# Splitting expert weights tile by tile in a mixture-of-experts vision block (one Trainium2 core)

## The chip, the cores and the metric

One core of a Trainium2 chip runs the whole kernel. The metric is the device time of one execution in microseconds; three runs are shown with their median. Durations inside the kernel come from one further execution that was profiled.

The engines are called TensorE (PE, with PEld for its weight loads), VectorE (DVE), ScalarE (ACT), GpSimd (POOL) and SyncE (SP, whose queue is SPq). Each works its own queue in order. They meet at semaphores.

## The reference

64 images of 3 x 64 x 64 become 1024 tokens of 256 features; then one layer of attention inside each image (16 tokens, 16 heads) and one feed-forward layer with experts:

```
h = patches @ W.T + b + pos_emb                        # 1024 x 256
h = h + attention(layernorm(h))                        # causal, 16 tokens of an image
x = layernorm(h)
scores = softmax(x @ gate_w.T)                         # 8 experts
idx = top2(scores + gate_bias)
for e in range(8):
    y += gate_e * ((silu(x @ w1[e].T) * (x @ w3[e].T)) @ w2[e].T)
z = (silu(x @ sw1.T) * (x @ sw3.T)) @ sw2.T            # shared experts
out = h + y + z
```

## The kernel before, in words

The 1024 tokens are eight tiles of 128 (`TILES`). Each engine's program is a list of stages run by a `slot(c)` for c from -4 to 9; a stage is called for tile c plus or minus some offset, so that in one slot the tiles are at different stages. The order inside an engine's slot is written out by hand. On VectorE (lines 655 to 679) slot c begins with `attended(c)` and `norm_ffn(c - 1)` and ends with `embedded(c + 4)`. On ScalarE (474 to 491) the latent's copy `latent_copy(c + 2)` comes after `key_blocks_b(c + 1)`. On SyncE slot c is `ffn_rows(c - 1)`, which stores normalised rows once `norm_ffn(c - 1)` is done, then `values_in(c + 1)`, eight small DMAs that fetch the values laid out by head, and `expert_weights(c)`, which loads the three matrices of expert c. `attend(c)` on TensorE waits for `values_in(c)`.

**The shared experts** go through `shared_up(g)`, `shared_t(g)` (transposes) and `shared_down(g)` on TensorE, `shared(g)` on VectorE and ScalarE, `shared_T(g)` (a copy) on ScalarE and `shared_add(g)` on VectorE, for token tile g. Tiles 0 to 5 are placed in the last slots and beside the routing, tiles 6 and 7 (`LATE` = 6) after the experts. `shared_banks(g)` names two PSUM banks, one for the transposes and one for the down product. For g = 2 to 5 the first is bank 4 or 6, the second always bank 5, so `shared_down(g)` has to wait until `shared_add(g - 1)` has read it (line 1056).

**Routing** (VectorE, 719 to 801) ranks the experts of each token, counts the rows of each expert, gives each row a slot, and writes one-hot tiles `lane1` and `what`. From these, 32 matmuls (line 1091) make a table of token numbers, gates and destination rows. The rows of an expert fill whole tiles of 128 slots. There are 23 such tiles (`SLOT_TILES`); `ce` is the number of tiles of an expert, a comparison of its row count with `C_THR` = 0, 128, 256, ... Tiles are in order of the experts. The expert of each tile is put in `ti`, and TensorE loads these 23 numbers into registers (`expert_numbers`, four loads), after `shared_down(5)`.

**The expert products** take fp32 operands as two fp32r parts, high and low: x W = x_h W_h + x_h W_l + x_l W_h. So the weights of all 8 experts are split first. `weight_blocks()` lists twelve blocks of 128 x 1024: eight of w1 and w3 (`we13`, one expert each) and four of w2 (`we2`, two experts each). ScalarE casts the high part (`high_part`, line 514), VectorE subtracts it from the weights for the low part (line 806). ScalarE does all twelve after the exponential of routing, between the stages of shared tiles 3 to 5. VectorE does all twelve after `shared(5)`, with `shared_add(4)` after the second, and ahead of the first tile. TensorE waits for `w_low` = 12 ahead of the first product.

**The high parts lie in memory that attention used** (`blk`: its third 0 holds key blocks `kx`, 1 the values `vn`, 2 the fetched values `vx`). The low parts are written over the loaded weights.

**The tile loop** on TensorE is `up(j + 1)` (6 matmuls of 512 columns), `gathered(j + 3)` (2 transposes of gathered rows), `hidden(j)` (2 transposes), `down(j - 1)` (6 matmuls of 256). GpSimd gathers rows by indirect DMA and scatters results, ScalarE and VectorE make the hidden layer. VectorE's turn for tile j is `hidden(j + 1)`, `gathered_low(j + 3)` and the low part of `ehT`. At the end SyncE fetches the scattered rows, and VectorE and TensorE add them.

Of the kernel before, what the change touches and what calls it, by code (L numbers as in the profile page):

```python
# [30 lines left out]
F32 = mybir.dt.float32  # L31
# [6 lines left out]
P = 128  # L38
# [3 lines left out]
D = 256  # L42
# [68 lines left out]
def build(nc, xp, w_emb, w_qd, w_kv, w_o, w_gs, w_s2, w_e13, w_e2, rows, consts, out):  # L111
    ctx = ExitStack()
    with ctx:
# [70 lines left out]
        with ExitStack() as first:  # L184
# [8 lines left out]
            th, hsT = ([sb_first(f"{n}{u}", [P, SINTER]) for u in (0, 1)] for n in ("th", "hsT"))  # L193


        we13h, we2h, we13l, we2l = (sb(n, [P, E, w], F32R) for n, w in (
            ("we13h", KD * 2 * INTER), ("we2h", KI * D), ("we13l", KD * 2 * INTER), ("we2l", KI * D)))
        xgT, ehT = ([sb(f"{n}{u}", [P, 2, D], F32R) for u in (0, 1)] for n in ("xgT", "ehT"))
        kx = [blk[:, 0, u].rearrange("p (a h k) -> p a h k", a=NB, h=HPH) for u in (0, 1)]
        vx = [blk[:, 2, u].rearrange("p (a d) -> p a d", a=NB) for u in (0, 1)]  # L200
        vn = [blk[:, 1, u, 0:D] for u in (0, 1)]
        blk_flat = blk[:].rearrange("p a b c -> p (a b c)")


# [13 lines left out]
        def added(engine, g):  # L218
# [3 lines left out]
            else:  # L222
                engine.wait_ge(s["acc_ok"], g + 1)

        names = """ld_const ld_row ld_emb0 ld_emb1 ld_qd ld_kv ld_o ld_s ld_e x_in0 x_in1 zeros padded posb_ok
            emb h_ok h_stat h_aggr h_var h_rstd xn_ok xnT_ps xnT_ok qlat
            qc_ok qs_ok qr_ok l_stat l_aggr l_var l_rstd l_norm l_gam lat_ok latT_ps latT_ok qT_ps qT_ok
            k_ps kc_ok ks_ok kr_ok v_ps vn_ok vn_out0 vn_out1 vx_in0 vx_in1 kT_ps kx_ok
# [8 lines left out]
        xn2_free = (s["xn2_free0"], s["xn2_free1"])  # L237
        vn_out = (s["vn_out0"], s["vn_out1"])
        vx_in = (s["vx_in0"], s["vx_in1"])
        gat = [s[f"gat{r}"] for r in range(RING)]  # L240
        sct = [s[f"sct{r}"] for r in range(RING)]
        yg_in = [s[f"yg{r}"] for r in range(len(PIECES))]
# [7 lines left out]
        def shared_banks(g):  # L250


            return pj[g][0:2] if g < 2 else (at[g % 2][0], at[g % 2 if g >= LATE else 0][1])

        def weight_blocks():

            return ([tuple(w[:, e, :] for w in (we13, we13h, we13l)) for e in range(E)]
                    + [tuple(w[:, e:e + 2, :].rearrange("p e n -> p (e n)") for w in (we2, we2h, we2l))
                       for e in range(0, E, 2)])

        def by_head(ap):
            return ap.rearrange("p (h e) -> p h e", e=HD)
# [14 lines left out]
        @block.sync  # L277
        def _(sp):
            sp.dma_start(xt[0][:], xp[0]).then_inc(x_in[0], 16)
            sp.dma_start(wemb[:, KF // 2:], w_emb[:, KF // 2 * D:]).then_inc(s["ld_emb1"], 16)  # L280
            sp.dma_start(row[:], rows).then_inc(s["ld_row"], 16)
            sp.dma_start(wqd[:], w_qd).then_inc(s["ld_qd"], 16)
            sp.dma_start(wkv[:], w_kv).then_inc(s["ld_kv"], 16)

            def patches(g):

                sp.wait_ge(s["emb"], g - 1)
                sp.dma_start(xt[g % 2][:], xp[g]).then_inc(x_in[g % 2], 16)

            sp.dma_start(wo[:], w_o).then_inc(s["ld_o"], 16)  # L290
            sp.dma_start(wgs[:], w_gs).then_inc(s["ld_s"], 16)
            sp.dma_start(ws2[:], w_s2).then_inc(s["ld_s"], 16)
            patches(2)
            patches(3)
            v_tok = v_rows.rearrange("(g a k) (f h d) -> g h k f a d", g=TILES, k=T, f=HALF, h=HPH)

            def values_out(g):
                sp.wait_ge(s["vn_ok"], g + 1)
                sp.dma_start(v_rows[g * P:(g + 1) * P, :], vn[g % 2]).then_inc(vn_out[g % 2], 16)

            def values_in(g):

                u = g % 2
                if g == 0:
                    sp.wait_ge(s["padded"], 8)
                if g > 1:
                    sp.wait_ge(s["pv_ps"], g - 1)
                sp.wait_ge(vn_out[u], 16 * (g // 2 + 1))
                for h in range(HPH):
                    sp.dma_start(vx[u][h * T:(h + 1) * T, :, h * HD:(h + 1) * HD].rearrange("k (f a) d -> k f a d", f=HALF),  # L310
                                 v_tok[g, h]).then_inc(vx_in[u], 16)

            def expert_weights(e):
                sp.dma_start(we13[:, e, :], w_e13[e]).then_inc(s["ld_e"], 16)
                sp.dma_start(we2[:, e, :], w_e2[e]).then_inc(s["ld_e"], 16)

            def ffn_rows(g):
                sp.wait_ge(s["xn2_ok"], g + 1)
                sp.dma_start(xn_rows[g * P:(g + 1) * P, :], xn2[g % 2][:]).then_inc(xn2_free[g % 2], 16)

            def slot(c):
                run(ffn_rows, c - 1)
                run(values_in, c + 1)
                if c > -2:
                    run(patches, c + 5)
                run(values_out, c + 2)
                run(expert_weights, c)

            for c in SLOTS:
                slot(c)  # L330

            for r in range(RING):
                sp.wait_ge(sct[r], 16 * len(range(r, SLOT_TILES, RING)))
            y_tok = y_rows[0:TOKENS * TOPK, :].rearrange("(g p k) d -> p g k d", p=P, k=TOPK)
            for r, (a, n) in enumerate(PIECES):
                sp.dma_start(yg[r], y_tok[:, a:a + n]).then_inc(yg_in[r], 16)
            for g in range(0, TILES, 2):
                added(sp, g)
                sp.dma_start(out[g * P:(g + 1) * P, :], acc[:, g, :]).then_inc(s["out_a"], 16)
            sp.wait_ge(s["out_a"], 16 * PAIRS)  # L340
            sp.wait_ge(s["out_b"], 16 * PAIRS)
# [81 lines left out]
        def _(act):  # L423
# [47 lines left out]
            def ffn_copy(g):  # L471
                copy(xn2T[:, g, :], at[g % 2][1][:, 0:D], "xn2T_ps", g + 1, "xn2T_ok")

            def slot(c):
                if c == TILES + 1:
                    shared_T(1)
# [3 lines left out]
                run(exp, c)  # L480
                if c == TILES:
                    shared_T(0)
                run(key_blocks_a, c + 1)
                run(exps_copy, c)
                run(key_blocks_b, c + 1)
                if c == TILES - 1:
                    shared(1)
                run(latent_copy, c + 2)
                if c == TILES - 3:
                    shared(0)  # L490
# [15 lines left out]
            act.wait_ge(s["d_max"], 1)  # L506
            nc.scalar.activation(rt[:, 0, :], rt[:, 0, :], ACT.Exp).then_inc(s["d_exp"], 1)

            act.wait_ge(s["ld_e"], 32 * E)
            blocks = iter(weight_blocks())  # L510

            def high_part():
                w, high, _ = next(blocks)
                nc.scalar.copy(high, w).then_inc(s["w_high"], 1)

            for _ in range(5):
                high_part()
            for g in range(3, LATE):
                shared(g)
                shared_T(g - 1)  # L520
                for _ in range(3 if g < 5 else 1):
                    high_part()
            shared_T(LATE - 1)

            def gathered_high(j):
# [34 lines left out]
        def _(dve):  # L560
# [94 lines left out]
            def slot(c):  # L655
# [9 lines left out]
                run(latent_stats, c + 3)  # L665
                if c == TILES:
                    shared_add(0)
                run(logits, c - 1)
                run(row_sum, c + 1)
                if c == TILES - 3:  # L670
# [6 lines left out]
                run(embedded, c + 4)  # L677
                if c == TILES - 3:
                    shared_up(0)

            def shared_tanh(g):
                u = g % 2
# [102 lines left out]
                                        ALU.is_equal).then_inc(s["lanes"], 1)  # L785
            shared_add(2)
            shared(4)

            dve.wait_ge(s["tab_ps"], 1)
            row1, gates = bank[7][:, 256:256 + SLOT_TILES], bank[7][:, 256 + SLOT_TILES:256 + 2 * SLOT_TILES]  # L790
# [10 lines left out]
            nc.vector.tensor_scalar(ti[:], tf[:], float(E - 1), None, ALU.min).then_inc(s["et_ok"], 1)  # L801
            shared_add(3)
            shared(5)
            for n, (w, high, low) in enumerate(weight_blocks()):
                dve.wait_ge(s["w_high"], n + 1)
                nc.vector.tensor_tensor(low, w, high.bitcast(F32), ALU.subtract).then_inc(s["w_low"], 1)  # L806
                if n == 1:
                    shared_add(4)

            def low(dst, src, at, done, got):  # L810

# [20 lines left out]
            for j in range(SLOT_TILES):  # L832
                if j + 1 < SLOT_TILES:
                    hidden(j + 1, (j + 1) % 2)
                if j + 3 < SLOT_TILES:
                    gathered_low(j + 3)
                low(ehT[j % 2], bank[4 + j % 2][:, 0:INTER], j + 1, "ehT_ok", "ehT_hi")
            shared(LATE)
            shared(LATE + 1)
            for r, (a, n) in enumerate(PIECES[1:]):  # L840
# [10 lines left out]
        def _(pe):  # L851
# [186 lines left out]
            def shared_t(g):  # L1038
# [1 line left out]
                if 2 <= g < 4:  # L1040
                    pe.wait_ge(s["lg_ok"], TILES - 3 + g)
                elif 4 <= g < LATE:
                    pe.wait_ge(s["hsT_ok"], g - 1)
                elif g == LATE + 1:
                    pe.wait_ge(s["y_ok"], SLOT_TILES)
                transposed(shared_banks(g)[0], hs[g % 2], KS, "hsT_ps")
# [5 lines left out]

            def shared_down(g):
                pe.wait_ge(s["hsT_ok"], g + 1)
                if 2 < g < LATE:
                    pe.wait_ge(s["acc_ok"], g)
                for k in range(KS):
                    m = nc.tensor.matmul(shared_banks(g)[1][:, 0:D], hsT[g % 2][:, k * P:(k + 1) * P], ws2[:, k, :],  # L1058
                                         start=k == 0 and g < LATE, stop=k == KS - 1)
# [33 lines left out]
            m.then_inc(s["tab_ps"], 1)  # L1093
            shared_t(4)
            shared_down(4)
            shared_t(5)

            def gathered(j):

# [28 lines left out]

            def up(j, weights):
                pe.wait_ge(s["xgT_ok"], j + 1)  # L1130
                split_product(bank[2 + j % 2][:], xgT[j % 2], weights).then_inc(s["eh_ps"], 1)

            def hidden(j):
# [2 lines left out]

            def down(j, weights):
                pe.wait_ge(s["ehT_ok"], j + 1)
                split_product(bank[6 + j % 2][:, 0:D], ehT[j % 2], weights).then_inc(s["y_ps"], 1)

            gathered(0)
            gathered(1)
            shared_down(LATE - 1)
            of = expert_numbers()
            pe.wait_ge(s["w_low"], len(weight_blocks()))
            up(0, up_weights(of[0]))
            gathered(2)
            for j in range(SLOT_TILES):
# [19 lines left out]
def constants():  # L1168
# [16 lines left out]
    c[:, C_CAUSAL:C_CAUSAL + T] = np.where(np.arange(T)[None, :] <= (p % T)[:, None], 0.0, -3.0e38)  # L1185
    e = np.arange(E)
    c[:, C_LT:C_LT + E * E] = (e[None, :] < e[:, None]).reshape(-1)
    c[:, C_THR:C_THR + E] = P * e
    c[:, C_TILE:C_TILE + SLOT_TILES] = np.arange(SLOT_TILES)
    c[:, C_MHALF] = -0.5  # L1190
    c[:, C_HEAD:C_HEAD + HPH] = p[:, None] // HD == np.arange(HPH)[None, :]
# [48 lines left out]
```

## Time and profile before

| | us |
|---|---|
| median of 3 runs (lowest, highest) | 237.71 (237.56, 239.93) |
| the profiled execution's own time | 238.49 |
| its span, first to last instruction | 236.6 |
| TensorE busy | 204.2 |
| VectorE busy | 147.7 |
| ScalarE busy | 97.2 |
| GpSimd busy | 76.4 |
| mean granted TensorE clock, share of full | 0.95 |

A busy time is the sum of an engine's instructions in the span. A matmul's end is modelled, so a busy TensorE isn't one at its peak. 1.9 us lie around the span. All times in the rows count from the span's start.

### The profile page before, as it was taken

What the parts mean: (1) busy time and instruction counts of PE and PEld (TensorE: products, weight loads), DVE (VectorE), ACT (ScalarE), POOL (GpSimd) and SP (SyncE); (2) the same over time, 40 slices, a digit from 0 to 9 for tenths busy, and PEclk for the clock granted to TensorE, in tenths of its full rate; (3) what the DMA queues carried; (4) which work ended last, traced back from release to release, by engine and by line L of the source; (5) the groups of instructions that cost most, each with busy time, mean ns of one, the idle gap of its engine ahead of it and who ended that gap; (6) DMA issues with size and microseconds to landing.
All of it is one profiled execution on the core that took longest, in us unless ns stands there. A gap on an engine that the chain in (4) does not pass through costs nothing.

```text
span 236.6 us, 4081 instructions
## 1 busy us (share of the span) xinstructions
PE 204.2 (86%) x1418; PEld 153.4 (65%) x1418; DVE 147.7 (62%) x393; ACT 97.2 (41%) x250; POOL 76.4 (32%) x117
## 2 busy tenths in 40 slices
PE   7487999999999989859989686119999999999993
PEld 3365777787877755547546475017888888887572
DVE  0325588887787855723799729994665665664245
ACT  2002573665636656303847312003554554554220
POOL 9112430522415220000000017103577777734300
PEclk9959999999999999979999889858999999999999
DMA  6952233527465264455000002100232332421294
GB/s 240 364 237 89 22 92 39 209 45 250 82 195 155 57 188 82 128 147 177 0 0 0 3 0 90 44 0 27 74 103 94 108 110 89 103 78 44 80 347 174
DMA packets 28867, 25.82 MB, mean 109 GB/s; under 512 B 19120, under 2 KB 22192, under 8 KB 28720
## 3 DMA queue, kind: packets, MB, share of 16 engines
q1 hardware_dynamic: 25632, 17.85, 25.7%
q0 software_dynamic: 2208, 6.03, 8.3%
q10 hardware_dynamic: 1008, 1.69, 2.0%
q8 instruction: 12, 0.20, 0.3%
q14 instruction: 7, 0.06, 0.1%
HBM read 19.39 MB, written 6.16 MB: 108 GB/s over the span
## 4 chain that ended last, share of the span: by engine, by line
PE 65%; DVE 19%; DMA 7%; issue 3%; ACT 2%; POOL 1%; SPq 1%; DVEq 0%; POOLq 0%; ACTq 0%
PE bank L855 37%; PE bank L861 10%; PE bank L876 7%; PE bank L933 7%; DVE we13l L806 4%; DMA row<-rows 3%; DMA blk<-y_rows 3%; PE bank L1091 2%; DVE we2l L806 2%; PE bank L1058 2%; ACT blk L451 1%; DMA y_rows<-ks,tb 1%; DVE hs L690 1%; DVE hs L684 1%; DVE acc L698 1%
## 5 line engine op out<-in xcount | busy, mean ns | idle before, releaser
L855 PE MATMUL bank<-we13h,xgT 128*128 x92 | 30.0, 408 | 9.8 <-DVE xgT L813 9.8
L360 POOL TENSOR_TENSOR st<-st,cst 128x1 f32<-128x1 f32 x24 | 13.4, 561 | 74.0 <-DVE st L572 74.0
L855 PE MATMUL bank<-wgs,xn2T 128*128 128x512 f32 (+1 forms) x96 | 33.1, 476 | 0.0
L451 ACT ACTIVATE blk<-bank,cst 128x256 f32<-128x256 f32 x64 | 25.1, 484 | 7.7 <-PE bank L861 7.7
L876 PE MATMUL bank<-wemb,xt 128*128 128x256 f32 x96 | 24.7, 401 | 0.0
L855 PEld LDWEIGHTS bank<-we13h,xgT 128*128 128x128 f32 x92 | 16.2, 195 | 12.2 <-issue 10.2
L531 ACT ACTIVATE qr<-bank 128x256 f32<-128x256 f32 x23 | 8.8, 384 | 36.3 <-PE bank L855 36.3
L818 DVE SCALAR_TENSOR_TENSOR kr<-qr,bank 128x256 f32<-128x256 f32 x23 | 9.7, 422 | 22.4 <-ACT qr L531 22.4
L400 POOL DMA_INDIRECT qc<-xn_rows,tb x12 | 11.9, 993 | 34.6 <-DVE tb L792 31.2
L855 PEld LDWEIGHTS bank<-wgs,xn2T 128*128 128x128 f32 x96 | 15.7, 191 | 10.7 <-issue 10.5
L876 PEld LDWEIGHTS bank<-wemb,xt 128*128 128x128 f32 x96 | 18.5, 203 | 3.3 <-DMA wemb<-w_emb 0.6
L855 PE MATMUL bank<-we2h,ehT 128*128 x92 | 20.4, 303 | 0.0
L1058 PE MATMUL bank<-ws,hsT 128*128 128x256 f32 x64 | 15.8, 395 | 5.0 <-DVE acc L698 5.0
L1058 PEld LDWEIGHTS bank<-ws,hsT 128*128 128x128 f32 x64 | 12.0, 194 | 8.5 <-issue 5.9
L400 POOL DMA_INDIRECT qs<-xn_rows,tb x11 | 10.6, 964 | 16.9 <-PE bank L861 14.2
L406 POOL DMA_INDIRECT y_rows<-kc,tb x12 | 11.9, 988 | 9.3 <-ACT kc L430 7.4
L855 PE MATMUL bank<-we13l,xgT 128*128 x46 | 14.6, 400 | 0.0
L855 PEld LDWEIGHTS bank<-we2h,ehT 128*128 128x128 f32 x92 | 14.0, 189 | 0.6 <-issue 0.6
L430 ACT COPY hsT<-bank 128x512 f32<-128x512 f32 x8 | 4.7, 587 | 21.5 <-PE bank L861 21.5
L933 PE MATMUL bank<-blk,pT 128*32 128x128 f32 x256 | 9.1, 283 | 4.3 <-issue 4.3
L406 POOL DMA_INDIRECT y_rows<-ks,tb x11 | 10.9, 989 | 5.6 <-ACT ks L430 2.9
L861 PE MATMUL bank<-cst,kr 128*128 128x128 f32 x62 | 11.9, 273 | 0.5 <-DVE kr L821 0.5
(146 smaller groups left out, 413.2 us busy)
## 6 DMA issues: line engine op xcount, KB each, us to landing
we<-w_e SPq DMA_DIRECT2D x8, 512.0 KB, 4.0
xt<-xp SPq DMA_DIRECT2D x7, 384.0 KB, 3.7
we<-w_e SPq DMA_DIRECT2D x8, 256.0 KB, 4.3
blk<-y_rows SPq DMA_DIRECT2D x4, 512.0 KB, 5.5
wgs<-w_gs SPq DMA_DIRECT2D x1, 1032.0 KB, 9.9
v_rows<-blk SPq DMA_DIRECT2D x8, 128.0 KB, 2.6
blk<-v_rows SPq DMA_DIRECT2D x64, 16.0 KB, 2.3
xn_rows<-xn SPq DMA_DIRECT2D x8, 128.0 KB, 2.7
```

The lines of the kernel that those rows point to most:

```text
L360: nc.gpsimd.tensor_tensor(st[u][:, src + 1:src + 2], st[u][:, src:src + 1], cst[:, C_MHALF:C_MHALF + 1], ALU.pow).then_inc(s[tag + "_rstd" ...
L400: nc.gpsimd.indirect_dma_start(out=xg[j % RING], out_offset=None, in_=xn_rows, in_offset=bass.IndirectOffsetOnAxis(ap=tb[:, 1, j:j + 1], a ...
L406: nc.gpsimd.indirect_dma_start(out=y_rows, out_offset=bass.IndirectOffsetOnAxis(ap=tb[:, 2, j:j + 1], axis=0), in_=ye[j % RING], in_offset ...
L451: m = nc.scalar.activation(kx[u][:, :, hd, :], pj[u][1][:, 0:D].rearrange("p (a k) -> p a k", k=T), ACT.Copy, scale=cst[:, C_HEAD + hd:C_H ...
L531: nc.scalar.activation(et[b], bank[2 + b][:, 0:INTER], ACT.Tanh, scale=0.5).then_inc(s["e_tanh"], 1)
L806: nc.vector.tensor_tensor(low, w, high.bitcast(F32), ALU.subtract).then_inc(s["w_low"], 1)
L818: nc.vector.scalar_tensor_tensor(eh[b], et[b], 1.0, hps[:, 0:INTER], ALU.add, ALU.mult).then_inc(s["e_gate"], 1)
L855: m = nc.tensor.matmul(dst, a, b, start=n == 0, stop=n == len(pairs) - 1)
L861: m = nc.tensor.transpose(dst[:, b * P:(b + 1) * P], src[:, b * P:(b + 1) * P], ident)
L876: m = nc.tensor.matmul(pj[u][0][:, 0:D], xt[u][:, k, :], wemb[:, k, :], start=k == 0, stop=k == KF - 1)
L933: m = nc.tensor.matmul(b[n * QG:(n + 1) * QG, gr * P:(gr + 1) * P], zone(queries, hf, im), blocks(hf * IPT + im), start=hf == 0, stop=hf = ...
L1058: m = nc.tensor.matmul(shared_banks(g)[1][:, 0:D], hsT[g % 2][:, k * P:(k + 1) * P], ws2[:, k, :], start=k == 0 and g < LATE, stop=k == KS ...
```

## The change

It has five parts.

1. `C_THR` begins with -1 instead of 0, so that an expert without rows also gets a tile. Then tile j belongs to an expert up to j.
2. The twelve blocks have an order by need, `NEED`: the blocks of w1 and w3 of experts 0 to 3, w2 of 0 and 1, w13 of 4, w2 of 2 and 3, and so on. Each `up(j)` and `down(j)` with j < 8 waits for its own block's count on `w_low`.
3. The splits are spread. ScalarE: blocks 0 to 2 in slots 3 to 5, 3 and 4 in slot 7, 5 in slot 8, 6 to 9 after the exponential of routing, 10 and 11 after the copies of shared tiles 2 and 3. VectorE: blocks 0 to 3 at the end of slots 4 to 7, 4 in slot 8 after `shared_add(0)`, 5 in the routing stage after `shared(4)`, 6 after `shared(5)`, 7 to 11 at the end of the turns of tiles 0 to 4. Each expert's load has its own semaphore.
4. The high parts change places in memory, so that those of experts 0 to 2 lie where attention holds nothing. `vn` moves into the place of expert 3's.
5. `shared_banks(g)` for g = 2 to 5 gives one bank for both uses, 4 for even tiles and 6 for odd ones. The wait of `shared_down(g)` for `shared_add(g - 1)` goes; `shared_t(g)` waits for `shared_add(g - 2)` for g = 4 and 5.

```diff
-        we13h, we2h, we13l, we2l = (sb(n, [P, E, w], F32R) for n, w in (
-            ("we13h", KD * 2 * INTER), ("we2h", KI * D), ("we13l", KD * 2 * INTER), ("we2l", KI * D)))
+        we2h, we13h, we13l, we2l = (sb(n, [P, E, w], F32R) for n, w in (
+            ("we2h", KI * D), ("we13h", KD * 2 * INTER), ("we13l", KD * 2 * INTER), ("we2l", KI * D)))
...
-        vn = [blk[:, 1, u, 0:D] for u in (0, 1)]
+        KEPT = 3 * KD * 2 * INTER
+        vn = [blk[:, 1].rearrange("p u c -> p (u c)")[:, KEPT + u * D:KEPT + (u + 1) * D] for u in (0, 1)]
...
-            return pj[g][0:2] if g < 2 else (at[g % 2][0], at[g % 2 if g >= LATE else 0][1])
+            return pj[g][0:2] if g < 2 else (at[g % 2][0], at[g % 2][g >= LATE])
...
+        NEED = [(13, 0), (13, 1), (13, 2), (13, 3), (2, 0), (13, 4), (2, 2), (13, 5), (2, 4), (13, 6), (2, 6), (13, 7)]
...
+            def high_part(n):
+                last, (w, high, _) = weight_blocks()[n]
+                act.wait_ge(ld_e[last], 32)
+                nc.scalar.copy(high, w).then_inc(s["w_high"], 1)
...
+                    act.wait_ge(s["pv_ps"], TILES)
+                    high_part(5)
                 run(key_blocks_a, c + 1)
                 run(exps_copy, c)
                 run(key_blocks_b, c + 1)
+                if c in (3, 4, 5):
+                    high_part(c - 3)
                 if c == TILES - 1:
                     shared(1)
+                    act.wait_ge(vn_out[0], 16 * PAIRS)
+                    act.wait_ge(vn_out[1], 16 * PAIRS)
+                    high_part(3)
+                    act.wait_ge(s["s_ps"], TILES - 1)
+                    high_part(4)
...
-            act.wait_ge(s["ld_e"], 32 * E)
...
-            for _ in range(5):
-                high_part()
+            for n in range(6, 10):
+                high_part(n)
             for g in range(3, LATE):
                 shared(g)
                 shared_T(g - 1)
-                for _ in range(3 if g < 5 else 1):
-                    high_part()
+                if g < 5:
+                    high_part(7 + g)
...
                 if c == TILES:
                     shared_add(0)
+                    low_part(4)
...
+                if c in (4, 5, 6, 7):
+                    low_part(c - 4)
+
+            def low_part(n):
+                w, high, low = weight_blocks()[n][1]
+                dve.wait_ge(s["w_high"], n + 1)
+                nc.vector.tensor_tensor(low, w, high.bitcast(F32), ALU.subtract).then_inc(s["w_low"], 1)
...
             shared_add(2)
             shared(4)
+            low_part(5)
...
             shared_add(3)
             shared(5)
-            for n, (w, high, low) in enumerate(weight_blocks()):
-                dve.wait_ge(s["w_high"], n + 1)
-                nc.vector.tensor_tensor(low, w, high.bitcast(F32), ALU.subtract).then_inc(s["w_low"], 1)
-                if n == 1:
-                    shared_add(4)
+            low_part(6)
+            shared_add(4)
...
                 low(ehT[j % 2], bank[4 + j % 2][:, 0:INTER], j + 1, "ehT_ok", "ehT_hi")
+                if 7 + j < len(NEED):
+                    low_part(7 + j)
...
                 elif 4 <= g < LATE:
-                    pe.wait_ge(s["hsT_ok"], g - 1)
+                    pe.wait_ge(s["acc_ok"], g - 1)
...
                 pe.wait_ge(s["hsT_ok"], g + 1)
-                if 2 < g < LATE:
-                    pe.wait_ge(s["acc_ok"], g)
...
             def up(j, weights):
                 pe.wait_ge(s["xgT_ok"], j + 1)
+                weights_split(13, j)
...
             def down(j, weights):
                 pe.wait_ge(s["ehT_ok"], j + 1)
+                weights_split(2, j)
...
-            pe.wait_ge(s["w_low"], len(weight_blocks()))
+
+            def weights_split(kind, j):
+                if j < E:
+                    pe.wait_ge(s["w_low"], NEED.index((kind, j if kind == 13 else j // 2 * 2)) + 1)
...
-    c[:, C_THR:C_THR + E] = P * e
+    c[:, C_THR:C_THR + E] = np.where(e == 0, -1, P * e)
```

## Rows read from the trace of the kernel before

**Rows 1.** The page's chain that ended last, by line.

```profile
PE bank L855 37%; PE bank L861 10%; PE bank L876 7%; PE bank L933 7%; DVE we13l L806 4%; DMA row<-rows 3%; DMA blk<-y_rows 3%; PE bank L1091 2%; DVE we2l L806 2%; PE bank L1058 2%; ACT blk L451 1%; DMA y_rows<-ks,tb 1%; DVE hs L690 1%; DVE hs L684 1%; DVE acc L698 1%
```

**Rows 2.** The chain in order of time: start us, us, engine, tile, line.

```profile
108.91 1.73 PE bank L1058 x8
...
132.88 0.34 DVE acc L698
...
135.98 4.55 PE bank L1091 x32
...
144.22 2.29 DVE we13l L806 x2
...
146.85 6.80 DVE we13l L806 x6
153.65 4.54 DVE we2l L806 x4
...
158.78 2.92 PE bank L855 x6
...
162.04 1.39 PE bank L855 x6
```

**Rows 3.** Timelines of VectorE and TensorE, 133 to 147: start, us, instructions [idle before].

```profile
133.36 2.62 PE L1058 MATMUL bank<-ws,hsT 128*128 128x256 f32 x8 [1.93 <-DVE acc L698]
...
138.56 1.95 PE L1091 MATMUL bank<-wemb,pT 128*128 128x92 f32 x16
...
140.55 0.18 DVE L791 TENSOR_SCALAR tb<-bank 128x23 int32<-128x23 f32 x1 [5.95 <-PE bank L1091]
...
142.98 1.97 PE L1058 MATMUL bank<-ws,hsT 128*128 128x256 f32 x8 [2.03 <-DVE acc L698]
...
146.99 1.97 PE L1058 MATMUL bank<-ws,hsT 128*128 128x256 f32 x8 [1.05 <-DVE acc L698]
```

**Rows 4.** Windows: stretch, length, busy PE, PEld, DVE, ACT, POOL, clock, DMA.

```profile
135.00:136.00 1.00, 1.00 (x5) 0.82 (x4) 0.00 (x0) 0.00 (x0) 0.00 (x0) 0.50 0.00 0
...
159.00:160.00 1.00, 1.00 (x3) 0.81 (x4) 0.19 (x1) 0.00 (x0) 0.00 (x0) 0.50 0.00 0
...
175.58:213.50 37.92, 37.92 (x244) 33.42 (x241) 23.51 (x60) 19.49 (x60) 26.67 (x28) 1.00 0.32 97
```

**Rows 5.** Timelines of the engines in slots 3 to 9.

```profile
65.58 0.26 ACT L430 COPY latT<-bank 64x128 f32<-64x128 f32 x1 [0.72 <-PE bank L905]
...
85.39 0.42 DVE L639 TENSOR_TENSOR on<-bank,sx 128x256 f32<-128x256 f32 x1 [2.07 <-PE bank L933]
...
93.91 0.69 DVE L690 SCALAR_TENSOR_TENSOR hs<-hs,bank 128x512 f32<-128x512 f32 x1 [1.87 <-PE bank L855]
95.02 0.42 DVE L639 TENSOR_TENSOR on<-bank,sx 128x256 f32<-128x256 f32 x1 [0.42 <-PE bank L933]
...
96.22 5.46 SPq L310 DMA_DIRECT2D blk<-v_rows  x8
...
103.28 1.49 PE L933 MATMUL bank<-blk,pT 128*32 128x128 f32 x32 [3.22 <-issue]
...
106.28 0.37 ACT L430 COPY oT<-bank 128x256 f32<-128x256 f32 x1 [7.04 <-PE bank L861]
...
110.13 0.41 DVE L578 TENSOR_SCALAR xn<-acc,st 128x256 f32<-128x256 f32 x1 [0.66 <-POOL st L360]
...
113.14 0.17 DVE L653 COPY lg<-bank 128x8 f32<-128x8 f32 x1 [2.04 <-PE bank L855]
```

**Rows 6.** The splits of w1 and w3, by tile: duration ns min/median/max, first and last start.

```profile
L514 ACT CAST we13h<-we x8: 1029/1041/1048, 114.0 to 124.8; 128x1024 fp32r<-128x1024 f32 x8
L806 DVE TENSOR_TENSOR we13l<-we,we13h x8: 1207/1212/1237, 144.1 to 152.4; 128x1024 fp32r<-128x1024 f32 x8
```

**Rows 7.** Gathers into `qc`: the second one's issue (timeline), and DMA to landing.

```profile
142.74 0.96 POOL L400 DMA_INDIRECT qc<-xn_rows,tb  x1 [0.30 <-issue]
...
DMA to landing us min/median/max: 2.7/2.8/2.8
```

More of the change, by code:

```diff
@@ L223, in added @@
                 engine.wait_ge(s["acc_ok"], g + 1)
-        names = """ld_const ld_row ld_emb0 ld_emb1 ld_qd ld_kv ld_o ld_s ld_e x_in0 x_in1 zeros padded posb_ok
+        names = """ld_const ld_row ld_emb0 ld_emb1 ld_qd ld_kv ld_o ld_s ld_e0 ld_e1 ld_e2 ld_e3 ld_e4 ld_e5 ld_e6 ld_e7 x_in0 x_in1 zeros padded posb_ok
             emb h_ok h_stat h_aggr h_var h_rstd xn_ok xnT_ps xnT_ok qlat
@@ L239, in build @@
         vx_in = (s["vx_in0"], s["vx_in1"])
+        ld_e = [s[f"ld_e{e}"] for e in range(E)]
         gat = [s[f"gat{r}"] for r in range(RING)]
@@ L250, in shared_banks @@
         def shared_banks(g):
-            return pj[g][0:2] if g < 2 else (at[g % 2][0], at[g % 2 if g >= LATE else 0][1])
+            return pj[g][0:2] if g < 2 else (at[g % 2][0], at[g % 2][g >= LATE])
         def weight_blocks():
-            return ([tuple(w[:, e, :] for w in (we13, we13h, we13l)) for e in range(E)]
-                    + [tuple(w[:, e:e + 2, :].rearrange("p e n -> p (e n)") for w in (we2, we2h, we2l))
-                       for e in range(0, E, 2)])
+            return [(e, tuple(w[:, e, :] for w in (we13, we13h, we13l))) if kind == 13 else
+                    (e + 1, tuple(w[:, e:e + 2, :].rearrange("p e n -> p (e n)") for w in (we2, we2h, we2l)))
+                    for kind, e in NEED]
+        NEED = [(13, 0), (13, 1), (13, 2), (13, 3), (2, 0), (13, 4), (2, 2), (13, 5), (2, 4), (13, 6), (2, 6), (13, 7)]
         def by_head(ap):
@@ L313, in expert_weights @@
             def expert_weights(e):
-                sp.dma_start(we13[:, e, :], w_e13[e]).then_inc(s["ld_e"], 16)
-                sp.dma_start(we2[:, e, :], w_e2[e]).then_inc(s["ld_e"], 16)
+                sp.dma_start(we13[:, e, :], w_e13[e]).then_inc(ld_e[e], 16)
+                sp.dma_start(we2[:, e, :], w_e2[e]).then_inc(ld_e[e], 16)
             def ffn_rows(g):
@@ L507, in _ @@
             nc.scalar.activation(rt[:, 0, :], rt[:, 0, :], ACT.Exp).then_inc(s["d_exp"], 1)
-            act.wait_ge(s["ld_e"], 32 * E)
[L510 to L514, printed above, removed]
-            for _ in range(5):
-                high_part()
+            for n in range(6, 10):
+                high_part(n)
             for g in range(3, LATE):
@@ L1095, in _ @@
             shared_down(4)
-            shared_t(5)
+            shared_t(LATE - 1)
             def gathered(j):
```

## Prediction

> **What bounds the kernel now.** I read the page's chain first, then the chain in order of time, then the timeline of each engine where the chain leaves TensorE. By line [rows 1], TensorE holds about two thirds of the end, but 6% belongs to VectorE's line 806, the low parts of the expert weights, which compute nothing for a token. In order of time [rows 2] this is one block: low parts from 144.22 to 158.19 us, 2.29 + 6.80 + 4.54 = 13.6 us for twelve, 1.14 each from start to start, and only then the first product of an expert tile at 158.78. Just before it the chain goes VectorE (132.88), TensorE's `shared_down(3)` (133.36) and the routing table's 32 matmuls (135.98), the last two on a clock that had fallen [rows 3, 4]. From 158.78 to some 214 us the chain is TensorE alone, a tile each 2.53 us (37.92 us for 15 tiles [rows 4]), and VectorE is busy 23.51/15 = 1.57 us of it. The slots ahead of routing are TensorE too, except the last two, where `attend` waits for values that SyncE fetches [rows 5].
>
> **The change part by part.** The sum is made against the profiled execution, 238.49 us with a span of 236.6; the median of the three timed runs is 0.78 lower, and I subtract that at the end. The threshold -1 adds no instruction. All experts already have rows with such inputs, as far as one can tell from 2048 choices over 8 experts, so the tiles stay 23.
>
> High parts, ScalarE. Twelve casts as before, 1.04 us each [rows 6], about 0.96 from start to start. Three go into slots 3 to 5 ahead of the latent's copy, before which ScalarE idled 0.72 us [rows 5] in slot 3 and more in the two after it: at most 0.3 late. The copy's reader stands behind the 32 score matmuls on TensorE (that shape took 1.49 us at the lower clock, about 1 at the full one), so nothing is lost; with that cover gone it would be 0.3. Two in slot 7 lie in 7.04 us of idle [rows 5]. The sixth follows the copy of the first shared tile and fits before the next one's. Seven less or later casts in the routing stage free ScalarE there, where nobody waited for it. Cost 0, bounds 0 to 1.
>
> Low parts in the slots, VectorE. Number 0 ends slot 4, where VectorE idled 2.07 us [rows 5]: free. Number 1 stands behind `shared_up(0)`, which can't start before 93.91; it ends its turn at about 93.91 + 0.61 + 0.07 + 1.14 = 95.74, and `attended(6)`, which started at 95.02, is 0.7 late. That is on the path: behind it are `norm_ffn(5)`, SyncE's `ffn_rows`, the eight issues of `values_in(7)` (5.46 us) and `attend(7)` at 103.28, for which TensorE idled 3.22 us [rows 5]. Cost +0.7. Number 2 lies in the idle time before `attended(7)`: free. Number 3 is queued ahead of `norm_ffn(7)`, where VectorE idled 0.66 us [rows 5]: 1.14 - 0.66 = +0.5, on the path through `ffn_t(7)`, `gate(7)` and the routing. Number 4 lies in the 2.04 us before the last logits [rows 5]: free. Sum +1.2; bounds 0.5 (if the starts overlap better) and 4.6 (four parts uncovered).
>
> The Trainium skill has a rule against number 3: in "SBUF — State Buffer", section "Who interferes with whom", a VectorE instruction with two SBUF inputs and a GpSimd instruction that reads SBUF fully block one another. Low part 3 and `rstd_heads(7)` would then run one behind the other, and the sum be 0.6 higher. No row here shows the pair side by side.
>
> `shared_down` without its wait. `shared_down(3)` stood 1.93 us for `shared_add(2)` [rows 3]. Now it needs `hsT_ok` alone, which is there, and starts at 131.43. TensorE then has no such gap; at the full clock the eight matmuls take 1.73 [rows 2] and the 32 of the table about 2 x 1.83 = 3.65 (the second half took 1.95 with its last end [rows 3]; the first ran with a granted clock of 0.50, that is 1.2 GHz [rows 4]). The lane tiles are written by 132.88 [rows 2], before 133.16. So the table is done at 136.8 instead of 140.53: -3.7. If the clock falls all the same, it is -1.9. Low part 5 lies in VectorE's 5.95 us before the table [rows 3], now about 2.2: still free.
>
> From the table to the first expert product. Call the table's end T: the first product stood at T + 18.25. What VectorE does up to `shared(5)` is unchanged and ends at T + 3.7 (144.22 [rows 2]). `shared_down(4)` no longer waits its 2.03 us for `shared_add(3)` [rows 3]. `shared_t(5)` waits for `shared(5)` and is done at T + 4.1. The second gather is issued at T + 2.2 and takes 2.8 to land [rows 7], so its transposes end at T + 5.25, and `shared_down(5)`, also without its 1.05 us wait [rows 3], at about T + 7.0. VectorE meanwhile has low part 6 (1.14), `shared_add(4)` (0.34) and two subtractions of the gathered rows: T + 5.9, under that cover. Next on TensorE's queue are four loads of 23 expert numbers into registers. They were hidden under the low parts, and the trace has no row for them: all that it shows is that they fit in the 10 us between `shared_down(5)` and 158.78 [rows 2, 3]. Bounds: 0, and 8 uncovered. The nearest rows are other instructions that a queue works off: an issue on SyncE's queue is 5.46/8 = 0.68 us, one on GpSimd's 0.96 [rows 5, 7]. I take 0.7 for each of the four, the nearer kind as it moves no data of a tile: 2.8, of which 1.7 lies beside the matmuls of `shared_down(5)`, +1.1. First product at T + 8.1: 18.25 - 8.1 = -10.1.
>
> For a register load the Trainium skill has a price of its own, in "Runtime: NRT & Kernel Launch", section "Instruction fetch mechanics": about 200 ns per register. By that, called an estimate, 23 registers are 4.6 us, 2.9 uncovered, and the sum 1.8 higher. No run here shows it yet.
>
> The first tiles. `up(0)` took 2.92 us at the lower clock, its like 1.39 [rows 2, 4]; with TensorE's gaps now under 1 us I expect the full clock: -1.5. Against that, low parts 7 to 11 stand at the ends of VectorE's first five tiles: 1.57 + 1.14 = 2.71 against 2.53, and the first tiles go faster than 2.53, as they have no `down`. I followed both queues: from tile 1 VectorE is the later one, by up to 0.2 for each `down`, and the last block (low 11) is ready some 0.5 after `up(7)` wants it. +0.7; bounds 0 and 5.7 (all five uncovered). Sum -0.8. After that nothing changes: the rest of the loop and the tail are as before.
>
> **Sum:** +1.2 - 3.7 - 10.1 - 0.8 = -13.4. 238.49 - 13.4 = 225.1; less 0.78: **224.3 us**.
>
> **The rivals.**
> (a) The register loads are the new wait: 4.6 us or more, up to the 8 that the rows allow. For: they have lost all their cover, and TensorE's queue can't pass them. Against: nothing. 226 to 231, typically 226.5.
> (b) VectorE is the new bound: the low parts delay each slot's chain and the first tiles fully. Instead of 1.2 + 0.7 it costs 4.6 + 3 (half of the last five): +5.7, 230. For: VectorE is busy for most of each slot. Against: the idle stretches of [rows 5] lie just where the parts go.
> (c) More is given back than I count: the loads are covered and the slots cost 0.5. 222.5.
> (d) The other side: the clock. If the product loop ran at 1.2 GHz, because TensorE now waits a little for VectorE in each of the first tiles, then a tile costs 4.9 us instead of 2.53 (1.53 more for `up` [rows 2], and the rest in proportion). It eats 13.4 us from the sixth tile on; with ten such tiles the kernel takes 224.3 + 24 = 248. Against: waits of 0.2 us in 2.5; a wait of 1.05 us at 146 us left the clock alone, since the down product behind it took 1.97 [rows 3].
> (e) The change doesn't do what it says: the splits still stand together ahead of the first product, because some semaphore is only reached then. It would be 237.7 + 1.2 - 3.7 = 235. Against: every wait is on a count reached in the order of the list.
>
> **How the numbers follow.** Forecast 0.50, (a) 0.24, (b) 0.09, (c) 0.12, (d) 0.02, (e) 0.03. The time is that of the forecast. From 221.0 to 229.0 the range takes in the forecast with its bounds, (c), and most of (a); left out are its far end, (b), (d) and (e), some 0.19. A measurement of this kernel tells 1% from no change. Faster by over 1% (under 235.3): all but (d) and half of (e), 0.96. Within 1%: 0.02. Slower by over 1%: 0.02.
>
> **What would show it.** In the profile after: line 806's group in three places, with no stretch of twelve; `attend(7)` 0.7 later, the last logits 1.2 later; the table's matmuls at full clock, done near 138.0 (136.8 + 1.2); the first product near 146; the tile loop at 2.53 us each from tile 7 on. The forecast fails if TensorE idles over 3 us ahead of the first product with VectorE done (a), if `up(1)` to `up(7)` are over 3 us apart (b), or if the granted clock in the loop is 0.50 (d).

## The result, and the profile after

The changed kernel takes 229.85 us in the median of four runs (229.13 to 230.34), the kernel before 238.09 beside it: a ratio of 0.964 [0.958, 0.970]. It is faster, by 8.2 us and not by the 13.4 forecast. 224.3 was forecast and 229 was the end of the range. The profiled execution took 230.34 us with a span of 228.5 (before 238.49 and 236.6), so the spans differ by 8.1 us too, and those are what the traces can explain.

The page's chain by line, which answers to [rows 1]:

```profile
PE bank L874 42%; PE bank L880 11%; PE bank L895 9%; PE bank L952 7%; DMA blk<-y_rows 3%; PE bank L1082 2%; PE bank L1075 2%; PE bank L1108 2%; ACT blk L455 1%; DMA qc<-xn_rows,tb 1%; POOL st L364 1%; DMA y_rows<-ks,tb 1%; PE bank L924 1%; DVE acc L865 1%; DVE blk L862 1%
```

The low parts are gone from it. New in this list are GpSimd's line 364, the reciprocal root, and the gathers' DMA. The chain in order of time (start, length, what), beside [rows 2]:

```profile
103.70 1.93 PE bank L952 x32
...
109.68 0.43 DVE acc L655
...
111.05 1.54 POOL st L364
...
115.70 0.18 DVE lg L664
...
135.71 3.56 PE bank L1108 x32
139.27 0.02 issue
139.29 0.19 DVE tb L811
...
144.90 1.73 PE bank L1075 x8
146.63 3.54 issue
150.17 2.38 PE bank L874 x6
152.56 0.43 PE bank L880 x2
152.98 2.01 PE bank L874 x6
```

Read the gaps between milestones, not the starts. Those of before not among [rows 5] and [rows 2] are from the same views: `attend(5)` at 84.18, `residual(7)` at 108.11, `hidden(22)` at 217.24.

| stretch | before | after | difference | forecast |
|---|---|---|---|---|
| start to `attend(5)` | 84.18 | 83.84 | -0.3 | 0 |
| `attend(5)` to `attend(7)` (103.28 / 103.70) | 19.10 | 19.86 | +0.8 | +0.7 |
| to `residual(7)` (108.11 / 109.68) | 4.83 | 5.98 | +1.2 | 0 |
| to the last logits (113.14 / 115.70) | 5.03 | 6.02 | +1.0 | +0.5 |
| to the table (140.53 / 139.27) | 27.39 | 23.57 | -3.8 | -3.7 |
| to the first expert product (158.78 / 150.17) | 18.25 | 10.90 | -7.4 | -10.1 |
| to `hidden(22)` (217.24 / 209.76) | 58.46 | 59.59 | +1.1 | -0.8 |
| to the end of the span (236.6 / 228.5) | 19.36 | 18.74 | -0.6 | 0 |

Two rows hold most of the miss: the way to the first product (2.7 us short) and the loop (1.9 short). The three rows from `attend(5)` to the last logits give another 1.7. The first and the last row take back 0.9. In the last it is the DMA `blk<-y_rows`, 5.7 us against 6.3, and no part of the change explains that.

Ahead of the first product TensorE idles 3.54 us with nothing that released it. `shared_down(5)` is over at 146.63, and VectorE had written the low part of tile 0's gathered rows at 145.0. What stands between is on TensorE's own queue, and the view of the tile `ti` shows it (duration ns min/median/max, first and last start), after:

```profile
L1127 PEldq TENSOR_LOAD <-ti x4: 820/1125/1485, 144.5 to 148.0; - x4
```

and before, where I should have looked for it:

```profile
L1110 PEldq TENSOR_LOAD <-ti x4: 820/1125/1478, 147.0 to 150.5; - x4
```

From the first of the four loads to the start of the last it is 3.5 us. With the last, of 1.24 us, and some register arithmetic behind it TensorE's queue is busy for 5.6 us, from 144.5 to 150.17. In the kernel before the same work lay from 147.0 to about 152.5, under the twelve low parts.

### The profile page after: what moved, and what is told of

It is laid out like the page before. It is cut to its first block, busy times and chain, and to the rows that moved or that the text cites. A ratio compares the mean times of both kernels' runs of the same rounds, so it can differ in the third digit from the quotient of the medians.

```text
span 228.5 us, 4096 instructions
## 1 busy us (share of the span) xinstructions
PE 205.0 (90%) x1418; PEld 153.5 (67%) x1418; DVE 147.2 (64%) x393; ACT 97.5 (43%) x250; POOL 78.7 (34%) x117
## 4 chain that ended last, share of the span: by engine, by line
PE 75%; DVE 7%; issue 6%; DMA 5%; ACT 2%; POOL 2%; SPq 0%; POOLq 0%; DVEq 0%; ACTq 0%
PE bank L874 42%; PE bank L880 11%; PE bank L895 9%; PE bank L952 7%; DMA blk<-y_rows 3%; PE bank L1082 2%; PE bank L1075 2%; PE bank L1108 2%; ACT blk L455 1%; DMA qc<-xn_rows,tb 1%; POOL st L364 1%; DMA y_rows<-ks,tb 1%; PE bank L924 1%; DVE acc L865 1%; DVE blk L862 1%
## 5 line engine op out<-in xcount | busy, mean ns | idle before, releaser
L364 POOL TENSOR_TENSOR st<-st,cst 128x1 f32<-128x1 f32 x24 | 14.3, 597 | 74.8 <-DVE st L583 74.8
L404 POOL DMA_INDIRECT qc<-xn_rows,tb x12 | 12.4, 1033 | 30.8 <-DVE tb L812 27.4
L895 PEld LDWEIGHTS bank<-wemb,xt 128*128 128x128 f32 x96 | 19.0, 207 | 3.7 <-issue 0.7
L1075 PE MATMUL bank<-ws,hsT 128*128 128x256 f32 x64 | 15.1, 381 | 0.7 <-ACT hsT L434 0.7
L952 PEld LDWEIGHTS bank<-blk,pT 128*32 128x32 f32 x256 | 7.3, 116 | 8.9 <-issue 8.9
```

The lines of the kernel that those rows point to most:

```text
L364: nc.gpsimd.tensor_tensor(st[u][:, src + 1:src + 2], st[u][:, src:src + 1], cst[:, C_MHALF:C_MHALF + 1], ALU.pow).then_inc(s[tag + "_rstd" ...
L404: nc.gpsimd.indirect_dma_start(out=xg[j % RING], out_offset=None, in_=xn_rows, in_offset=bass.IndirectOffsetOnAxis(ap=tb[:, 1, j:j + 1], a ...
L895: m = nc.tensor.matmul(pj[u][0][:, 0:D], xt[u][:, k, :], wemb[:, k, :], start=k == 0, stop=k == KF - 1)
L952: m = nc.tensor.matmul(b[n * QG:(n + 1) * QG, gr * P:(gr + 1) * P], zone(queries, hf, im), blocks(hf * IPT + im), start=hf == 0, stop=hf = ...
```

## The experiments

Each run is compared with the kernel before on its own chip, and chips differ a little; the ratio counts, and most verdicts rest on lines of the trace.

**Without the register loads**

```diff
-                for n in range(0, SLOT_TILES, 6):
-                    m = min(n + 6, SLOT_TILES)
-                    pe.load(expert_reg[n:m], ti[0:1, n:m])
-                return [pe.snap(r, min_val=0, max_val=E - 1) for r in expert_reg]
+                return [min(n // 3, E - 1) for n in range(SLOT_TILES)]
```

> The changed kernel without the loads of the 23 expert numbers; the products take fixed experts (tile j uses expert j // 3, at most 7), so the rows are multiplied by weights of other experts. Theory (register loads are the new wait, some 5.3 us from the issue of shared_down(5) to the first product): the 3.5 us of idle before the first product go, the clock stays at full and up(0) takes 1.4 instead of 2.4 us; the kernel is 4.5 to 5 us faster than the changed one, some 225 us. Rival (the idle has another cause, such as instructions still being fetched or a wait for the split weights): no more than 0.3 us faster.

223.78 us, ratio 0.935 [0.929, 0.941] where the changed kernel has 0.964 and 0.972. From its chain:

```profile
144.09 1.73 PE bank L1075 x8
145.82 1.39 PE bank L874 x6
147.21 0.22 PE bank L880 x2
147.43 1.40 PE bank L874 x6
```

The idle is gone, and `up(0)` takes 1.39 us instead of 2.38: the granted clock is 1.00 from 144 to 149 us. This kernel also lacks the register arithmetic and the addresses taken from registers, and has fewer instructions in all. So it shows that the 3.5 us come from this group, and the next runs tell the loads from the rest.

**Registers in pieces**

```diff
             of = expert_numbers()
+            expert_number(0, 2)
...
                     up(j + 1, up_weights(of[j + 1]))
+                    expert_number(j + 2, j + 3)
```

(`expert_number(n, m)` loads and snaps registers n to m - 1; `expert_numbers` keeps only its wait.)

> The changed kernel with two numbers loaded ahead of the first product and one more behind each up product, same result. Theory (0.23 us a register, in order with the matmuls on TensorE's queue): two registers cost 0.5 us and lie beside the matmuls of shared_down(5), each later one beside those of an up product (1.39 us): as fast as without any load, within 0.5 us, some 225.5 us. Rival (a load has a fixed price, or lets the matmuls drain first): each of the 21 single loads costs some tenths on the loop, the tile gets longer than 2.53 us and the gain is eaten, 229 to 235 us.

224.68 us, 0.940 [0.934, 0.945]; as good as no load at all within the intervals. This kernel has all the register arithmetic, the addresses from registers and even more instructions (4133 against 4096), and no idle ahead of the first product. Its view of `ti`:

```profile
L1129 PEldq TENSOR_LOAD <-ti x22: 296/306/729, 143.0 to 197.1; - x22
```

A load of one register mostly takes 0.3 us of the queue, one of two 0.73. Beside queued matmuls they cost next to nothing: from `up(0)` to `hidden(22)` it is 57.8 us here and 57.7 without any load.

**Loads twice, two attempts**

```diff
-                for n in range(0, SLOT_TILES, 6):
+                for n in 2 * list(range(0, SLOT_TILES, 6)):
```

> The changed kernel with the 23 numbers loaded twice, eight loads instead of four, same result. Theory (0.23 us a register): the idle before the first product is 3.5 + 5.3 = 8.8 us, and the kernel some 5.3 us slower, 235.5 us. Rival (other cause): idle unchanged, within 0.5 us of the changed kernel.

The idle was 3.56 us, and by that my theory had fallen. But TensorE's instructions in this kernel are the changed kernel's one for one, with four loads and not eight: the first loads' results were never used, and so they had been dropped when the kernel was compiled. So this run tells nothing on the theory and is a repetition of the changed kernel (231.55 us). The second attempt loads another set of registers, which the down products use:

```diff
+                again = [pe.alloc_register(f"again{n}") for n in range(SLOT_TILES)]
+                for n in range(0, SLOT_TILES, 6):
+                    m = min(n + 6, SLOT_TILES)
+                    pe.load(again[n:m], ti[0:1, n:m])
...
-                    down(j - 1, down_weights(of[j - 1]))
+                    down(j - 1, down_weights(of_down[j - 1]))
```

> The changed kernel with a second set of 23 registers loaded from the same numbers and used by the down products, so that the second loads can't be dropped, same result. Theory (0.23 us a register, in order): 5.3 us more of idle ahead of the first product, 8.8 to 9 in all, and the kernel 5 us slower than the changed one. Rival (the idle is a fixed time, whatever is loaded): 3.5 us again.

Its chain, and its view of `ti`:

```profile
143.47 1.73 PE bank L1075 x8
145.19 8.63 issue
153.82 2.92 PE bank L874 x6
```

```profile
L1127 PEldq TENSOR_LOAD <-ti x4: 818/1129/1479, 143.1 to 146.6; - x4
L1131 PEldq TENSOR_LOAD <-ti x4: 812/1028/1472, 147.9 to 151.1; - x4
```

8.63 us of idle, 5.1 more for 23 more registers: 0.22 us each. The time, one run, is 233.94 us, 2.7 to 4.1 over the changed kernel's two medians (229.85 and 231.27) and not the whole 5; from the table's end to the first product, where both ends lie in one trace, it is 15.9 us against 10.9.

**Low parts 1 to 3 in slot 6**

```diff
-                if c in (4, 5, 6, 7):
-                    low_part(c - 4)
+                for n in {4: (0,), 6: (1, 2, 3)}.get(c, ()):
+                    low_part(n)
```

> The changed kernel with low parts 1, 2 and 3 all at the end of slot 6, where VectorE idled 4.4 us, same result. Theory (low part 1 delays attended(6) by 0.7 us, low part 3 delays rstd_heads(7) on GpSimd from 0.55 to 1.54 us and norm_ffn(7) behind it by 1.0 to 1.5): attend(7) comes 0.7 us earlier, the reciprocal root takes 0.55 us, the last logits come 1.8 to 2.2 us earlier, and the kernel is faster by as much, some 228 us. Rival (the late logits are the clock's alone, fallen ahead of o_proj(7)): at most 0.7 us.

228.51 us, 0.955 [0.950, 0.961], which overlaps the changed kernel's interval, so the traces have to decide. First the changed kernel's timelines of VectorE and GpSimd in slots 5 to 8, then this kernel's:

```profile
93.56 0.69 DVE L709 SCALAR_TENSOR_TENSOR hs<-hs,bank 128x512 f32<-128x512 f32 x1 [1.87 <-PE bank L874]
94.17 1.22 DVE L698 TENSOR_TENSOR we13l<-we,we13h 128x1024 fp32r<-128x1024 f32 x1
95.30 0.42 DVE L650 TENSOR_TENSOR on<-bank,sx 128x256 f32<-128x256 f32 x1
...
110.96 1.22 DVE L698 TENSOR_TENSOR we13l<-we,we13h 128x1024 fp32r<-128x1024 f32 x1
112.69 0.41 DVE L589 TENSOR_SCALAR xn<-acc,st 128x256 f32<-128x256 f32 x1 [0.51 <-POOL st L364]
```

```profile
100.63 3.43 DVE L698 TENSOR_TENSOR we13l<-we,we13h 128x1024 fp32r<-128x1024 f32 x3
...
110.09 0.55 POOL L364 TENSOR_TENSOR st<-st,cst 128x1 f32<-128x1 f32 x1 [9.91 <-DVE st L583]
110.75 0.41 DVE L589 TENSOR_SCALAR xn<-acc,st 128x256 f32<-128x256 f32 x1 [0.66 <-POOL st L364]
```

With low part 3 in slot 7 the root took 1.54 us and VectorE, whose low part had ended, waited 0.51 for it. Without, it takes 0.55. From `residual(7)` to the last logits the seven profiled executions with low part 3 there take 6.01 or 6.02 us (all kernels of this document that keep it); the four with no instruction there 5.03 or 5.04. Low part 1 costs 0.5 in the mean: `attend(5)` to `attend(7)` takes 19.7 to 20.4 us in the seven with it, 19.1 to 19.6 in the five without.

**One SBUF input beside the root**

```diff
+                if c == 7:
+                    nc.vector.tensor_reduce(st[0][:, 39:40], we2[:, 0:2, :].rearrange("p e n -> p (e n)"), AX.X, ALU.add)
```

> The changed kernel with low parts 1 to 3 at the end of slot 6, and in the old place of low part 3 a sum over 1024 columns (VectorE, one SBUF input, about as long, result unused). Theory (two SBUF inputs on VectorE hold up a GpSimd instruction that reads SBUF): beside this instruction rstd_heads(7) takes 0.55 us as it does alone, and norm_ffn(7) is late by some 0.5 us, which is VectorE's own queue. Rival (any long instruction of VectorE holds GpSimd up): rstd_heads(7) takes 1.5 us again, norm_ffn(7) is late by 1.0 us or more.

Its timeline:

```profile
107.76 1.21 DVE L695 TENSOR_REDUCE st<-we 128x1 f32<-128x1024 f32 x1
107.85 0.55 POOL L364 TENSOR_TENSOR st<-st,cst 128x1 f32<-128x1 f32 x1 [8.39 <-DVE st L583]
108.89 0.40 DVE L589 TENSOR_SCALAR xn<-acc,st 128x256 f32<-128x256 f32 x1
```

As long an instruction in the same place, and the root takes 0.55 us inside it. `residual(7)` to the logits is 5.40: 0.36 us are VectorE's own queue, and the other 0.62 of low part 3 go with the held root.

This instruction differs from low part 3 in two ways: it has one input instead of two, and it writes one column instead of 1024. The changed kernel itself has a row that tells them apart. Here VectorE writes 512 columns, with one input in SBUF and the other in PSUM, and overlaps the same root by 0.31 us:

```profile
90.61 0.55 POOL L364 TENSOR_TENSOR st<-st,cst 128x1 f32<-128x1 f32 x1 [5.84 <-DVE st L583]
90.85 0.68 DVE L703 SCALAR_TENSOR_TENSOR hs<-th,bank 128x512 f32<-128x512 f32 x1
```

The root stays at 0.55 us, so a wide output alone doesn't hold it; the second SBUF input is what is left. Low part 0 does the same in slot 4. Beside it GpSimd's two instructions `qr<-qc,qs` (128x128), of which it overlaps the first, take 1.86 us together, and 0.86 in the kernel before:

```profile
82.74 1.30 DVE L698 TENSOR_TENSOR we13l<-we,we13h 128x1024 fp32r<-128x1024 f32 x1
82.92 1.86 POOL L385 TENSOR_TENSOR qr<-qc,qs 128x128 f32<-128x128 f32 x2
```

```profile
83.42 0.86 POOL L381 TENSOR_TENSOR qr<-qc,qs 128x128 f32<-128x128 f32 x2
```

No cost of that shows: `attend(5)` starts at 83.84, and started at 84.18 before.

**The banks alone**, on the kernel before:

```diff
-            return pj[g][0:2] if g < 2 else (at[g % 2][0], at[g % 2 if g >= LATE else 0][1])
+            return pj[g][0:2] if g < 2 else (at[g % 2][0], at[g % 2][g >= LATE])
...
-                    pe.wait_ge(s["hsT_ok"], g - 1)
+                    pe.wait_ge(s["acc_ok"], g - 1)
...
-                if 2 < g < LATE:
-                    pe.wait_ge(s["acc_ok"], g)
```

> The kernel before with the shared tiles' banks and waits of the changed one and nothing else, same result. Theory (the gap of 1.9 us ahead of shared_down(3) goes, and with it the fall of the clock in the table's matmuls): the table is done 3.7 us earlier, the twelve low parts behind it as well, and the kernel is 3.5 us faster than before. Rival (the shorter routing of the changed kernel came from the casts that left it): under 1 us.

235.47 us against 238.72 beside it: 3.3 us by the medians, 2.6 by the ratio of 0.989 [0.981, 0.997]. Forecast were 3.5, and the times can't tell these apart. The stretch can. Its chain, against [rows 2]:

```profile
133.55 3.56 PE bank L1089 x32
...
155.34 2.92 PE bank L855 x6
```

With the last logits at 113.54, the table is done 23.6 us behind them as in the changed kernel (before 27.4). The casts had no part in it, nor had low part 5.

**The last five low parts spread**, on top of the registers in pieces:

```diff
             gathered_low(1)
+            low_part(7)
             shared_add(LATE - 1)
+            low_part(8)
...
-                if 7 + j < len(NEED):
-                    low_part(7 + j)
+                if j in (1, 3, 4):
+                    low_part({1: 9, 3: 10, 4: 11}[j])
```

> The changed kernel with registers in pieces and the last five low parts spread (two ahead of hidden(0), three behind tiles 1, 3 and 4), low parts 0 to 3 in their slots as in the changed one, same result. Theory (five low parts in a row make VectorE the bound of the first tiles at 2.65 us each): with spread ones TensorE bounds the tiles at 2.53 from the second on, and the last expert tile ends 1 us earlier behind the first product than with pieces alone (where hidden(22) came 57.8 us behind up(0)). Rival (a loop bound elsewhere): the same 57.8 us.

224.2 us, 0.931 [0.923, 0.938]. The chain in the first tiles of the changed kernel, then of this one:

```profile
159.98 2.23 PE bank L874 x12
162.21 0.44 PE bank L880 x4
162.65 2.20 PE bank L874 x12
```

```profile
155.38 2.09 PE bank L876 x12
157.47 0.44 PE bank L882 x4
157.91 2.09 PE bank L876 x12
```

A tile takes 2.65 us in the changed kernel, in the mean of three, and 2.53 in this one. From `up(0)` to `hidden(22)` this kernel takes 56.9 us, the pieces alone 57.8, the changed kernel 59.6. So at full clock the five low parts in a row cost 0.9, and the fallen clock 1.8. In the repetition of the changed kernel below the clock stayed down longer, and the stretch took 60.8 us.

**All three mends**, with the changed kernel again on the same chip:

> The changed kernel itself, as a base on the chip of these runs. Every theory: as before, 0.964 of the kernel before, some 230 us, with 3.5 us of idle ahead of the first product.

> The changed kernel with three edits, same result: registers in pieces, low parts 1 to 3 at the end of slot 6, and of the last five low parts two ahead of hidden(0) and three behind tiles 1, 3 and 4. Theory (the costs are separate and add up: 6 to 7 us of register loads and the clock they let fall, 2 us in slot 7, 0.8 us in the first tiles): 9 to 10 us faster than the changed kernel, some 221 us. Rival (a gain in the slots is lost again in the wait for the gathered rows, or the loop is bound elsewhere): 224 to 225 us, no better than the pieces alone.

231.27 us (0.972 [0.964, 0.980]) and 221.47 us (0.930 [0.922, 0.939]): the three mends take another 9.8 us off the changed kernel, and 17.2 off the kernel before.

## Why the prediction was wrong

*The registers* (forecast: 2.8 us, 1.1 uncovered). This is the step that failed. I named the loads as uncovered and as a rival (a), but priced them with an issue on SyncE's queue, 0.7 us each, and wrote that the trace had no row for them. It had: 5.5 us of queue in the kernel before. With that row in its place the sum gives 227.0, inside the range; the other 2.9 us are in the terms below. The runs show 0.22 us for each of 23 further registers. The price of the Trainium skill ("Runtime: NRT & Kernel Launch", section "Instruction fetch mechanics"), about 0.2, is near it. Measured uncovered: 3.54. The remaining 0.3 of this stretch is a gather that landed later than I had reckoned: `shared_down(5)` ends 7.4 us behind the table's end and not 7.0.

*The clock in the first tiles* (forecast: full, -1.5). It followed from the first error: behind 3.5 us of idle the granted clock falls to 0.50, and `up(0)` and `up(1)` take 2.38 and 2.01 us; the loop was 1.8 us longer for it. Without the idle it ran at full, and then the loop's forecast of -0.8 nearly comes out, at -0.7: 57.8 against 58.5 before. Register loads and clock are 5.3 us, of which I had 1.1.

*Low part 3* (forecast +0.5, measured +1.0). Of the measured 0.98 us, 0.62 come from the root that the two SBUF inputs held, as the experiments and the row beside them show. That is the rule of the Trainium skill ("SBUF — State Buffer", section "Who interferes with whom") which I cited and left out of the sum; the trace agrees with it, by 0.62 us against the 0.6 that I had reckoned for it.

*The clock in slot 7* (not forecast, +1.2 in the profile). `attend(7)` to `residual(7)` takes 3.8, 4.8 to 5.0, or 5.8 to 6.0 us, depending on how long the clock stays down behind TensorE's idle there. Both of the latter occur for the changed kernel itself (5.98 and 4.94), so one profile can't tell whether it is a cost of the change. Over all twelve executions the longest kind stands in four of the seven with low part 1 and in none of the five without it, with means of 5.3 and 4.6 us. A part of it may thus be the change's; that is not shown.

*What came out:* low part 1 (+0.7; 0.8 in the profile, 0.5 in the mean); low parts 0, 2, 4 and 5 and all casts at nothing that the stretches show; the freed `shared_down(3)` at -3.8 against -3.7, its clock included; the backlog of VectorE in the first tiles, 0.9 against 0.7. Of the rivals, (a) took place with its sign, 3.5 us of idle with VectorE done, joined by the clock, which I had not tied to it. (b), (c), (d) and (e) did not. One row I misread: the 1.49 us of the score matmuls' shape were not all at the lower clock, as the granted clock was 0.90 in their first microsecond; wholly at 0.50 they take 1.93. Nothing in the sum hung on it.

## What to carry to other kernels

When a long stage on one engine goes, list every instruction that lay beside it on the others, and read each one's duration in the view of its own tile: loads into registers stand there although no engine counts them as busy. Price an idle of TensorE together with the matmuls behind it, as they may run at 1.2 GHz: the five profiled executions that idled 3.5 to 3.6 us ahead of the first product all paid for it. Values for registers are best loaded a few at a time, behind matmuls that are already queued, and work moved into an idle stretch of VectorE needs a look at what GpSimd does in that stretch, too.

## What the runs showed of the hardware

A load of expert numbers mostly holds TensorE's queue for 0.30 us for one register and for 0.8 to 1.5 us for six. A VectorE instruction with two SBUF inputs (1.22 us) stretched a one-column instruction of GpSimd from 0.55 to 1.54 us and one of 128x128 from 0.44 to 1.44; one with a single input (1.21 us) left the first at 0.55. After 3.5 to 3.6 us of idle the first product took 2.38 to 2.92 us in five executions, 2.38 in the changed kernel with a clock of 0.91 falling to 0.50; after 8.6 us 2.92, all at the lower level; after none 1.39. An idle of that length doesn't always do it: in slot 7 of the kernel with registers in pieces TensorE idled 3.37 us, and the granted clock stayed at 1.00. In the changed kernel's windows behind the idle (columns as in [rows 4]):

```profile
150.00:151.00 1.00, 0.83 (x3) 0.74 (x4) 0.00 (x0) 0.00 (x0) 0.00 (x0) 0.91 0.00 0
151.00:152.00 1.00, 1.00 (x4) 0.73 (x3) 0.00 (x0) 0.00 (x0) 0.00 (x0) 0.50 0.00 0
```
